# A fused cross-attention and feed-forward kernel: one transposition, three splits, one store and one landing moved

### What does this kernel compute?

```python
x = x + xattn(ctx, layernorm(x), fs, fs, ...)          # 16 heads of 64
#   xn = LN(ctx)*w1+b1;  ln = LN(layernorm(x))*w2+b2
#   q = (ln @ Wq) * (1 + scale) + shift;  k, v = split(xn @ Wkv)
#   out = softmax(q k^T / 8) v @ Wout
h = layernorm(x) @ weight @ aux_weight1 @ aux_weight2
x = x + tanh(h + bias)
```

### Which lines change?

In the setup, the transposition of the last context tile stands one kv product sooner on TensorE, and the splits of chunks 12 and 13 stand later on ScalarE and VectorE. The transposed x of tile 0 is fetched in the step "x0" and not behind the bias. The high split of tile 2 stands ahead of exp(0) of slot 1; the low splits of tiles 1 and 2 on GpSimd stand one step sooner. In SyncE's queue the store of a place-A tile stands ahead of the loads of the slot, behind the output store and the reads of x2. In slot 8 the landing's high split stands behind the evacuation of place A, and its low split behind the second subtraction of the maximum.

```diff
--- before.py
+++ after.py
@@ -203,8 +203,8 @@
                  ("stats", 3), ("norm", 3), ("turn", 2), ("load", 5), ("split", 8), ("split", 9),
                  ("turn", 3), ("load", 6), ("w3", 1), ("w3", 2), ("w3", 3), ("stats", 4), ("norm", 4)]
         beside = {0: [("split", 10), ("stats", 5), ("norm", 5)], 1: [("split", 11), ("load", 7), ("stats", 6), ("norm", 6)],
-                  2: [("turn", 4), ("stats", 7), ("norm", 7)], 3: [("split", 12)], 4: [("turn", 5)],
-                  5: [("turn", 6), ("split", 13)], 6: [("turn", 7)],
+                  2: [("turn", 4), ("stats", 7), ("norm", 7)], 4: [("turn", 5), ("split", 12)],
+                  5: [("turn", 6)], 6: [("turn", 7)], 7: [("split", 13)],
                   24: [("k0_load", 0)], 26: [("k0", 0)], 27: [("k0", 1)], 29: [("x0", 0)]}
         for g in range(4):
             beside[(9, 10, 12, 14)[g]] = [("fold", g)]
@@ -214,7 +214,7 @@
         for g in range(4):
             beside[13 + 2 * g] = beside.get(13 + 2 * g, []) + [("wst", g)]
         for n in range(4 * PAIRS):
-            pe_steps += [("kv", n)] + ([("turn", {1: 4, 3: 5, 4: 6, 6: 7}[n])] if n in (1, 3, 4, 6) else [])
+            pe_steps += [("kv", n)] + ([("turn", {1: 4, 3: 5, 4: 6, 5: 7}[n])] if n in (1, 3, 4, 5) else [])
             pe_steps += [("kb", n - 19)] if 19 <= n < 31 else []
             steps += [("kv", n)] + beside.get(n, [])
         kv_where = lambda n: (1 - n // 16, (n // 8) % 2, n % 8)
@@ -313,6 +313,7 @@
                 if step == "x0":
                     sp.wait_ge(s_slo, CHUNKS)
                     load_x(sp, 0, 0)
+                    load_xT(sp, 0)
                     load_x(sp, 1, 1)
                     sp.wait_ge(s_wstw, 16 * 16)
                     load_wst(sp, 0)
@@ -321,7 +322,6 @@
             for q in s_kvst:
                 sp.wait_ge(q, 16 * 16)
             load_bias(sp, 0)
-            load_xT(sp, 0)
             load_xT(sp, 1)
             load_v(sp, 0)
             for k in range(8):
@@ -1021,6 +1021,7 @@
                 u, r = t - 5, (t - 5) % RING
                 sp.wait_ge(s_y, u + 1)
                 sp.dma_start(out_t[bass.ds(u, 1), :, :].rearrange("o p d -> (o p) d"), xr[r]).then_inc(s_xout[r], 16)
+            store("A")
             next_wst("A")
             for kp in first_of_pair(t):
                 load_k(sp, kp + 1)
@@ -1032,7 +1033,6 @@
                 load_land(sp, t + 1)
             if m == TPB - 1 and t + 1 < T:
                 load_bias(sp, (t + 1) // TPB)
-            store("A")
             if t < T:
                 write_p(0)
             next_wst("B")
@@ -1179,22 +1179,22 @@
             if tile_of(t - 4) and t - 4 < LAST - 1:
                 ln2_stats(t - 4)
                 x2T_hi_part(t - 4)
-            if t > 1 and landed_in(t) is not None:
+            if t > 1 and t != TPB and landed_in(t) is not None:
                 land_hi(act, landed_in(t))
             if t == 0:
                 v_prepare_act(act, 0)
             if t < 2:
                 ln1_stats(act, t + 1, t + 1)
-            if t == 0:
-                xT_split_hi(act, 1)
+            if t < 2:
+                xT_split_hi(act, t + 1)
             if t < T:
                 exp(0)
-            if t == 1:
-                xT_split_hi(act, 2)
             if t < 2:
                 fold_n_act(act, 0, (range(3), range(3, 5))[t])
             elif t > 2:
                 evacuate("A")
+                if t == TPB:
+                    land_hi(act, TPB)
                 if t + 1 < T:
                     ln1_stats(act, t + 1, (t + 1) % RING)
             if t < T:
@@ -1381,11 +1381,13 @@
                 u = t - 5
                 pool.wait_ge(s_th, u + 1)
                 pool.tensor_tensor(xr[u % RING], xr[u % RING], hid, ALU.add).then_inc(s_y, 1)
+            if t == 0:
+                xT_split_lo(pool, 1)
             if t < T:
                 subtract_maximum(0)
-            if t == 0:
-                xT_split_lo(pool, 1)
-            if landed_in(t) is not None and t > 2:
+            if t == 1:
+                xT_split_lo(pool, 2)
+            if landed_in(t) is not None and t > 2 and t != TPB:
                 land_lo(pool, landed_in(t))
             if t == 1:
                 k_split_lo(pool, 0)
@@ -1394,11 +1396,12 @@
             if t == 0:
                 pow1(pool, 1)
             if t == 1:
-                xT_split_lo(pool, 2)
                 pow1(pool, 2)
             if t == 2:
                 land_lo(pool, 1)
                 xT_split_lo(pool, 3)
+            if t == TPB:
+                land_lo(pool, TPB)
             if t < T:
                 normalise(0)
                 normalise(1)
```

### What does the profiler show before the change?

One profiled execution on the slowest core, in us unless ns is written; L12 is line 12 of the kernel. 1 busy time (PEld: TensorE's weight loads), 2 busy tenths in 40 slices (PEclk: granted clock), 3 DMA queues, 4 the chain that ended last, 5 costly groups with the idle time before them and its releaser, 6 DMA issues.

```text
span 2059.7 us, 31428 instructions
## 1 busy us (share of the span) xinstructions
PE 2031.9 (99%) x9232; PEld 1687.4 (82%) x9232; DVE 1515.1 (74%) x2384; ACT 1318.5 (64%) x3005; POOL 1343.5 (65%) x1463
## 2 busy tenths in 40 slices
PE   8998999999999999999999999999999999999998
PEld 6787888888888888888888888888888888888887
DVE  7566667776777777777777777777777777777776
ACT  5455666676766666666666666666666666666654
POOL 2036767767676766767677676767677676767564
PEclk9999999999999999999999999999999999999999
DMA  7557988978787787878788787878767675766653
GB/s 258 180 173 220 251 235 231 255 221 247 227 221 214 212 235 200 233 199 223 207 223 222 209 224 204 233 196 222 220 179 205 174 210 174 205 181 192 180 170 118
DMA packets 502491, 431.55 MB, mean 210 GB/s; under 512 B 54833, under 2 KB 408241, under 8 KB 502321
## 3 DMA queue, kind: packets, MB, share of 16 engines
q1 hardware_dynamic: 502320, 429.54, 73.8%
HBM read 251.33 MB, written 178.06 MB: 208 GB/s over the span
## 4 chain that ended last, share of the span: by engine, by line
PE 83%; DMA 2%; issue 2%; ACT 2%; DVE 2%; POOL 1%; SPq 1%; DVEq 0%; ACTq 0%; POOLq 0%
PE bank L160 33%; PE bank L1092 21%; PE bank L165 17%; PE bank L1095 10%; DMA m_scratch<-evac 2%; PE bank L813 1%; PE bank L812 1%; POOL area L1359 1%; POOL area L1366 1%; DVE area L1231 0%; DVE N_lo L903 0%; DVE row_max L1236 0%; ACT evac L828 0%; ACT bank L908 0%; DMA area<-x_turned_dram 0%
## 5 line engine op out<-in xcount | busy, mean ns | idle before, releaser
L1359 POOL TENSOR_TENSOR area<-area,row_max 128x256 f32<-128x256 f32 x512 | 354.0, 712 | 155.0 <-DVE row_max L1236 155.0
L160 PE MATMUL bank<-M_hi,xT_hi 128*128 128x512 f32 x1024 | 399.3, 390 | 1.9 <-ACT xT_hi L936 1.9
L1092 PE MATMUL bank<-N_hi,pT_hi 128*128 128x512 f32 x1024 | 399.4, 390 | 1.0 <-DVE N_lo L903 0.8
L160 PE MATMUL bank<-M_lo,xT_hi 128*128 128x512 f32 x1024 | 398.7, 389 | 0.0
L1092 PE MATMUL bank<-N_lo,pT_hi 128*128 128x512 f32 x1024 | 398.5, 389 | 0.0
L1138 ACT CAST pT_hi<-turned 128x512 fp32r<-128x512 f32 x256 | 159.1, 622 | 317.4 <-DVE turned L1249 317.4
L1366 POOL TENSOR_TENSOR area<-area,row_inv 128x512 f32<-128x512 f32 x256 | 268.9, 1051 | 111.7 <-DVE row_inv L1245 111.7
L1383 POOL TENSOR_TENSOR area<-area 128x512 f32<-128x512 f32 x127 | 166.6, 1312 | 235.9 <-ACT area L1177 235.9
L1242 DVE TENSOR_REDUCE row_sum<-area 128x8 f32<-128x512 f32 x256 | 174.3, 681 | 179.3 <-ACT area L1133 179.3
L1258 DVE TENSOR_TENSOR pT_lo<-turned,pT_hi 128x512 fp32r<-128x512 f32 x256 | 197.5, 771 | 123.8 <-ACT pT_hi L1138 123.5
L165 PE MATMUL bank<-M_hi,xT_lo 128*128 128x512 f32 x1024 | 273.9, 389 | 1.0 <-POOL xT_lo L941 1.0
(11 more groups left out here) (179 smaller groups left out, 3937.5 us busy)
## 6 DMA issues: line engine op xcount, KB each, us to landing
p_scratch<-area SPq DMA_DIRECT2D x256, 256.0 KB, 2.6
p_moved<-p_scratch SPq DMA_DIRECT2D x512, 128.0 KB, 4.1
area<-x_dram SPq DMA_DIRECT2D x128, 256.0 KB, 4.4
area<-x_turned_dram SPq DMA_DIRECT2D x128, 256.0 KB, 4.0
x_scratch<-area SPq DMA_DIRECT2D x127, 256.0 KB, 3.0
x_moved<-x_scratch SPq DMA_DIRECT2D x508, 64.0 KB, 3.4
y_dram<-area SPq DMA_DIRECT2D x127, 256.0 KB, 3.5
land<-m_scratch SPq DMA_DIRECT2D x120, 256.0 KB, 2.8
```

The costliest lines, as they stand in the source:

```text
L160: mm = eng.matmul(ps, sh, mv, start=(n == 0), stop=False)
L1092: pe.matmul(O_ps[:], st(pT_hi, k), n_cols(mv, k), start=(k == 0 and mv is N_hi), stop=False)
L1359: last = pool.tensor_tensor(s, s, row.to_broadcast([P, 2, 4, J2]), ALU.subtract)
```

### How long did it take before?

| | |
|---|---|
| time, median of 3 runs | 2061.37 us (2057.66 to 2064.84) |
| time of the profiled execution | 2061.87 us |
| its span | 2059.7 us |
| PE busy | 2031.9 us, 99% |
| DVE, POOL, ACT busy | 74%, 65%, 64% |
| PE's granted clock, mean | 0.998 |
| DMA | 210 GB/s, mean |

### Faster or slower?

New time over old: 0.9972, so close to no change.

The changed kernel takes 2055.35 us (median of 17 runs, 2053.86 to 2058.59), the kernel before in the same comparison 2061.37 us (17 runs). The ratio is 0.9972, with a 95% interval of 0.9965 to 0.9980: 5.8 us faster, 4.1 to 7.2. That is 0.28%, just short of the 0.3% that the forecast thought a little more likely than not to be passed. The profiled execution took 2054.14 us, its span is 2051.9 us. The two profiled spans differ by 7.8 us, more than the medians do, since single executions scatter by some us; the medians decide, and the profiles say where.

What follows compares the result with a forecast made beforehand. The prediction took TensorE to bound the kernel. Its terms, 1.8 + 1.6 + 1.0 + 3.2 = 7.6 us, less about 1.0 of returning waits, left 6.6: 2061.4 - 6.6 = 2054.8 us, range 2050 to 2060.

Steps and rivals of the forecast that it cites:

- the 0.3% that the forecast thought a little more likely than not to be passed: Whole kernel: chance 0.54 of faster by over 0.3%, 0.43 of within 0.3%.
- a saving in the setup and the first slots reaches the end: Setup and slots 0 to 8: time saved there reaches the end undiminished, as everything later runs at TensorE's pace.
- The setup's term: Setup, kv product 8: of its 2.2 us wait for the last context tile's low part, about 1.8 us back.
- The terms of the store and the landing: M tiles: three waits for evacuation, 4.4 us, shrink by 3.2 through the earlier store and the later landing.
- The danger that was named beside them: Loads wait for ScalarE's evacuation, slot 8's landing holds V's fetch: stalls of about 1.5 us in several slots, about 2064 us.
- The term of x: Splits of x, tiles 0 to 2: about 1.6 us of the high-split waits and 1.0 of the low-split wait go.
- The term for waits that come back: As TensorE arrives earlier, some waits return at the next producer or transfer, about 1.0 us.
- the time can fall only by idle time of TensorE: Setup and slots 0 to 8: no matmul is added, so only TensorE's idle time there can be saved.

Runs made afterwards that it cites:

- a second profile: The changed kernel, with nothing altered, run once more beside the kernel before: 2056.03 us (7 runs), ratio 0.9974 (0.9963 to 0.9984).

### Why was the prediction right, and which terms of its sum were off?

**The main cause** of the 5.8 us: TensorE, 99% busy and the bound of the kernel, lost three pauses, and with them some of the stretches at its lower clock that follow such pauses. The 2.2 us in the setup and the 1.6 in slot 8 are gone, the 2.0 in slot 3 became 0.6. Each of the three was shown by putting its part back into the changed kernel: with the setup's part back the kernel took 2059.78 us, with the store's part back 2060.21, with the landing's part back 2059.52, against 2055.35 and 2056.03 for the changed kernel. The fourth part, on the splits and the fetch of x, is worth about 0.6 to 1.3 us (2056.64 with the old places of these splits and this fetch), within the scatter.

**That a saving in the setup and the first slots reaches the end** was right. The prediction said so because TensorE is busy for all of 500 us between 1000 and 1500 us. Put back alone, the setup's part, which acts before 70 us, cost the whole kernel 3.8 to 4.4 us by the medians. Added alone to the kernel before, it made it 1.9 to 2.3 us faster (interval 0.4 to 3.9). And in the two profiles the changed kernel is 7.8 us ahead at 1477 us and still 7.7 us ahead at its last matmuls.

**The setup's term**, 1.8 us for the earlier transposition of the last context tile and the splits moved out of its way, was right as a wait and a little small. The wait was 2.2 us and is gone altogether.

**The terms of the store and the landing**, 3.2 of 4.4 us of waiting for evacuation, were right as waits and a little large: 4.4 us in three waits became 1.7 (1.4 in a second profile), 2.7 to 3.0 less. With the store put back the longest of them was 1.7 us again; with the landing put back 1.6. The mechanisms were the ones named: the store stood behind 2.4 us of loads in the queue, and ScalarE stood still for the landing. The danger that was named beside them, that loads of weights and K now wait behind the store and stall several slots, did not show: no wait of TensorE in slots 2 to 9 of the changed kernel's profile falls on them, and its longest for an evacuation is 0.6 us.

**The term of x was right as waits, and most of it came back.** It was put at 1.6 + 1.0 = 2.6 us for the splits of tiles 0 to 2. The waits did go (2.9 us before, 0.2 after, 0.4 in the second profile). But TensorE then meets the next producer earlier: it waits 1.6 to 1.7 us for the high half of the turned p (the softmax weights) of tile 0, where it had waited 0.2. The chain of waits of the changed kernel shows what that p waits for:

```profile
163.34 3.40 DMA p_scratch<-area
...
168.12 3.61 DMA p_moved<-p_scratch
...
174.46 0.72 DVE turned L1249
175.21 0.63 ACT pT_hi L1138
```

p goes out to memory and comes back, 3.40 and 3.61 us, and VectorE turns it at 174.46; no part of the change shortens that. With the fetch and the splits of x put back the wait was 0.2 us again. There is a second return, in the fold of M: the early fetch stands among the transfers of the bias there. All five profiles with it, the changed kernel's two among them, show a wait for `stage_more` (pieces of the fold on their way out of TensorE's banks) of 0.7 to 2.3 us, and the three without it show none. That the fetch causes it is argued from this pattern: the splits of x that moved with it come only after that wait, but the fetch wasn't tried alone.

**The term for waits that come back** was thus too small: the waits that were to go did go, 7.6 and 7.7 us in the two profiles against a forecast of 7.6, but those that come back had been put at 1.0 us, where the wait for pT_hi alone gave back 1.4, the one for N_lo (L903) 0.3 and the one for `stage_more` 0.7 to 2.0, together 2.4 to 3.7.

**One term was missing, the clock.** The prediction said that the time can fall only by idle time of TensorE, and that step failed: matmuls also ran faster. Over 52 runs of the kernel before the mean granted clock was 0.9981, over 24 of the changed kernel 0.9991 (0.9992 in the first comparison, 0.9987 in the second). A thousandth of 2060 us is 2.06 us, and the runs are in keeping with it: those of the kernel before at 0.999 have a median of 2060.2 us (13 runs), those at 0.998 of 2062.6 (29 runs). So up to some 2 us of the gain are matmuls that no longer run at the lower clock. It is an upper estimate, since the mean also counts the last microseconds, in which TensorE has nothing left to do: in the profile of the kernel before its clock is 0.59 from 2056 to 2060 us, without a matmul there. The missing term made up for the waits that came back. The time was met within 0.6 us (2054.8 forecast, 2055.35 measured), and that is in part luck: the term for returning waits was 1.4 to 2.7 us too small, and the clock stood in no term.

**Why the parts cost more singly than together.** The ratios put the three pauses at about 3.5 us each (0.9989 for 0.9972, of 2061 us), over 10 us in all, against 5.8 for the whole change. Each 3.5 is uncertain by about 2.5 us. Where one part is put back, its wait returns (1.1 to 2.4 us by the profiles), and with it lower clock: the means were 0.9979 with the store's part back, 0.9982 with the landing's and 0.9987 with the setup's, which is 2.5, 1.9 and 0.8 us against 0.9991. But with all pauses present the mean is no lower, 0.9981, and taking away the setup's pause alone leaves it at 0.9980. So in these means the lower clock doesn't add up over the pauses: one pause of slots 3 or 8 comes with about as much of it as all of them. The setup's 0.8 us says little, as the second comparison of the changed kernel itself had a mean of 0.9987. Part of this is chance that no edit reaches: the wait for M_lo that ends at 24 us was 2.0 to 3.9 us in eight profiles, and in the four in which it was 3.0 or more, the ones with the store's, the landing's and x's part back and the changed kernel's second, a slow stretch followed it. The account is by the recorded clock; a run in which the pauses stay and only the clock is held up wasn't made, so the share of 2 us is inferred and not isolated, and why the parts cost more singly stays in part open.

### What carries over to other kernels?

When one engine is nearly always busy, sum its few waits and ask of each what the engine meets next once it arrives sooner: here taking away 2.9 us of waits for x bought less than 1.5 us, because a round trip through memory stood right behind. Look at the order of a transfer queue for a store that frees a buffer and stands behind loads that nobody needs yet, and at in-order engines for a landing that blocks a short evacuation. And price a pause of TensorE above its own length: look at the granted clock and at the spacing of the matmuls in the few microseconds behind it (here about 1.5 us on top of 2.2), and over several executions, since the same pause is followed by a slow stretch in one and not in the next.

### What did the runs show of the hardware?

- Pauses as short as 1.6 us were followed by a stretch at the lower clock (with the landing put back, matmuls 0.43 us apart for 0.23), though TensorE had been busy on both sides of it. The length alone doesn't decide it: in the kernel before the 2.2 us pause at 61 us was followed by one, and the 2.0 us pause of slot 3 and the 1.6 us pause of slot 8 were not; the 2.7 us wait of the changed kernel in the setup, from 21 to 24 us, was not, the 3.0 us one of its second profile was. A pause that a change brings can be followed by one as well: with the landing put back, the clock was 0.84 and then 0.74 in the 8 us from 144 us on, at the end of and behind the 2.3 us wait for `stage_more`.
- Executions of one program differ in such stretches: the changed kernel's first profile has none before its last matmul, its second has one. Over 52 runs the kernel before had mean clocks from 0.996 to 1.000 and times from 2058.11 to 2066.80 us. The Trainium skill, page "TensorE: Matmul & The Clock Gate", section "What's actually happening", says that the number of slow matmuls at the start of one and the same kernel varies from run to run. These runs show such a variation too, but behind pauses in the middle of a kernel.
